# Attention products grouped by four key blocks with column halves, and an expert stage with one weight chain

**Profiler page.** The page is one execution under the profiler, slowest core; times in us unless marked ns, Lnnn a source line. Parts: engine busy times, 40 slices in busy tenths (PEclk is TensorE's granted clock), DMA queues, the critical chain, the costliest instruction groups (busy, mean ns, idle before and its releaser), DMA issues. The chain is left out here.

```text
span 4031.6 us, 41947 instructions; the slowest of 8 cores (3950.1 to 4031.6 us)
## 1 busy us (share of the span) xinstructions
PE 2655.0 (66%) x13472; PEld 1142.5 (28%) x13472; DVE 1314.2 (33%) x1939; ACT 1338.1 (33%) x1852; POOL 723.9 (18%) x637
## 2 busy tenths in 40 slices
PE   5999737899625329669489977302242424499999
PEld 2333213333112114234144433100010101233443
DVE  3344436455312201112012111476535345300111
ACT  3677625677512102112012211331332333322221
POOL 0000001333100514235245533000211110000000
PEclk9999968999867669889799988656676768699999
DMA  6100154100296494963942557520000003460111
GB/s 142 38 23 23 33 142 161 33 23 28 53 192 111 64 187 67 174 117 56 197 78 35 89 97 147 177 86 8 8 16 8 16 8 120 117 144 32 42 42 37
DMA packets 107937, 319.88 MB, mean 79 GB/s; under 512 B 51710, under 2 KB 52350, under 8 KB 96448
## 3 DMA queue, kind: packets, MB, share of 16 engines
q0 software_dynamic: 64000, 183.11, 25.3%
q1 hardware_dynamic: 43728, 134.07, 10.9%
HBM read 1176.96 MB, written 76.21 MB: 311 GB/s over the span
## 5 line engine op out<-in xcount | busy, mean ns | idle before, releaser
L1989 PE MATMUL C_pmm<-C_xk,C_wk 128*128 128x512 bf16 x256 | 76.9, 473 | 438.1 <-DMA C_wk<-c_wkT 438.1
L1514 PE MATMUL M_ps<-B_wsx,M_xT 128*128 128x512 bf16 x1280 | 298.8, 387 | 80.6 <-DMA B_wsx<-b_w,R_widx 77.2
L1582 DVE TENSOR_TENSOR M_gb<-M_sil,M_ps 128x512 bf16<-128x512 f32 x156 | 107.3, 688 | 695.4 <-PE M_ptg L1525 497.1
L1550 ACT ACTIVATE M_sil<-M_ps 128x512 f32<-128x512 f32 x156 | 93.2, 597 | 655.3 <-PE M_ps L1514 490.2
L391 ACT ACTIVATE B_E<-B_S 128x1024 bf16<-128x1024 f32 (+1 forms) x320 | 275.7, 898 | 79.1 <-PE B_S L349 74.4
L391 ACT ACTIVATE A_E<-A_S 128x1024 bf16<-128x1024 f32 (+1 forms) x320 | 277.0, 897 | 75.0 <-PE A_S L349 71.4
L1514 PE MATMUL M_ps<-B_wsy,M_xT 128*128 128x512 bf16 x1216 | 275.1, 379 | 0.0
L1840 PE MATMUL D_psi<-D_U,D_wi 128*128 128x512 bf16 x1024 | 245.1, 382 | 18.8 <-DMA D_wi<-d_wiT 18.8
L1856 PE MATMUL D_pso<-D_wo,D_inter 128*128 128x512 bf16 x1024 | 221.7, 379 | 0.0
L1556 ACT ACTIVATE M_gT<-M_ptg 128x512 bf16<-128x512 bf16 x156 | 93.1, 597 | 319.5 <-PE M_ptg L1525 315.8
L1514 PEld LDWEIGHTS M_ps<-B_wsx,M_xT 128*128 128x128 bf16 x1280 | 127.2, 100 | 240.2 <-issue 97.2
(11 more groups left out here) (296 smaller groups left out, 4359.5 us busy)
## 6 DMA issues: line engine op xcount, KB each, us to landing
xm<-J_x SPq DMA_DIRECT2D x48, 512.0 KB, 3.0
J_x<-xm SPq DMA_DIRECT2D x32, 512.0 KB, 5.3
H_x<-xin SPq DMA_DIRECT2D x16, 512.0 KB, 3.7
A_rb<-z_rcps SPq DMA_DIRECT2D x32, 256.0 KB, 3.8
J_x<-xin SPq DMA_DIRECT2D x16, 512.0 KB, 5.2
z_r<-J_ru SPq DMA_DIRECT2D x16, 512.0 KB, 2.7
B_rb<-z_rcps SPq DMA_DIRECT2D x32, 256.0 KB, 3.8
W_r<-z_r SPq DMA_DIRECT2D x16, 512.0 KB, 14.6
```

What stands on the lines that cost most here:

```text
L1514: mm = t.matmul(ps[s % 2][:], xT[:, dt * 128:(dt + 1) * 128], ws[p][:, o:o + CH], start=(dt == 0), stop=(dt == NDT - 1))
L1550: s.activation(out=sil[:], in_=ps1[k % 2][:], func=AF.Silu).then_inc(sil_done.h, 1)
L1582: v.tensor_tensor(out=gb[s % 2][:], in0=sil[:], in1=ps3[s % 2][:], op=ALU.mult).then_inc(g_done.h, 1)
L1989: mm = t.matmul(pmm[c % 2][:], w[:, di * 128:(di + 1) * 128], src[:, di * T + c * CH:di * T + (c + 1) * CH], start=(di == 0), stop=(di == ...
```

**Starting point.**

| what | value |
|---|---|
| time, median of 3 runs | 4025.04 us (4023.07 to 4029.44) |
| span of the profiled execution, slowest core (3) | 4031.6 us |
| spans of the 8 cores | 3950.1 to 4031.6 us |
| mean granted TensorE clock of the cores | 0.836 to 0.842 |
| TensorE busy | 2655.0 us (66%) |
| VectorE busy | 1314.2 us (33%) |
| ScalarE busy | 1338.1 us (33%) |
| GpSimd busy | 723.9 us (18%) |

**Computes.**

```python
x = x + ln(attn0(ln(x)))                       # 16 heads of 64, causal
# inside the second block of layer 0, x = ln(x)
probs = softmax(mask(q @ k.T * 64 ** -0.5))    # causal
x = x + (probs @ v) @ wo.T
h = rmsnorm(x)
rprobs = softmax(h @ gate_w.T)
topw, topi = top_k(rprobs, 2); topw /= topw.sum()
for e in range(8):
    g = silu(h @ w1[e].T) * (h @ w3[e].T)      # 1024 -> 2048
    out += (g @ w2[e].T) * wfull[:, e]         # 2048 -> 1024
x = x + out
# layer 1: a recurrence (wkv) and a feed-forward with LoRA experts; not touched
```

**Modification.** In attention the work of four key blocks is issued together. The values product no longer has a 65th column: it writes the two heads of a pair into the two column halves of the array, and so into partitions 0 to 63 and 64 to 127 of one PSUM bank. The denominators come from separate matmuls with a block of ones, 32 columns wide, at four column positions (two heads by two key blocks); they land in another bank, go out through two DRAM tensors, and are added before the reciprocal. Normalising is one operation for both heads in place of two. The projections' pieces move to even slots; values products stand at slots 4a + 5, sums at 4a + 7.

In the expert stage the blocks go in sorted order with one set of weights. A second area of the same size holds the next expert. Block number k of an expert gathers part k (of four) of the next expert's weights there, the last block all parts that are left. VectorE copies the weights of every block, part by part, from one of two places, chosen by a register: the second area where the expert changes, otherwise the working area itself, onto itself. The route stage computes the indices for that.

```diff
@@ -216,30 +221,34 @@
             if rope:
                 parts.append((len(self.units) - 1, NDT))
             for i, part in enumerate(parts):
-                slot = (j - 1) * PER + i * (PER - 4) // len(parts)
+                slot = (j - 1) * PER + 2 * (i * (PER // 2 - 2) // len(parts))
                 self.pieces.setdefault(slot, []).append(part)
             self.of_pair[j] = len(self.units)
         self.of_pair[0] = 0
-        self.values = {}
-        for n, (j, qc, kb) in enumerate(STEPS):
-            slot = n + LAG + 1 if kb == 0 and n > 0 else n + LAG
-            self.values.setdefault(slot, []).append(n)
-        for slot in self.values:
-            self.values[slot].sort()
-        self.last = len(STEPS) + LAG + 1
+        self.last = len(STEPS) + BATCH
+
+    def values(self, slot):
+        a = slot - 5
+        return a if a >= 0 and a % BATCH == 0 and a < len(STEPS) else None
+
+    def sums(self, slot):
+        a = slot - 7
+        return a if a >= 0 and a % BATCH == 0 and a < len(STEPS) else None
 
     def ended(self, slot, rope_part):
         want = NDT if rope_part else NDT - 1
         return [u for u, m in self.pieces.get(slot, []) if m == want]
 
-    def iterations(self, slot):
-        return [STEPS[n][0] * NCH + STEPS[n][1] for n in self.values.get(slot, [])
-                if STEPS[n][2] == 4 * STEPS[n][1] + 3]
-
-
-def ends(it):
+
+def ends(a):
+    
+    j, qc, kb = STEPS[a]
+    return j * NCH + qc if kb == 4 * qc else None
+
+
+def batches_until(it):
     j, qc = it // NCH, it % NCH
-    return j * PER + (4, 12, 24, 40)[qc]
+    return (j * PER + (4, 12, 24, 40)[qc]) // BATCH
...
-        un = [K.sb(es, f"{tag}_un{i}", [W1, 2 * CH], F32) for i in range(UNS)]
-        rb = [K.sb(es, f"{tag}_rb{i}", [HD, 2 * CH], F32) for i in range(2)]
-        rc = K.sb(es, tag + "_rc", [128, 32], F32)
+        un = [K.sb(es, f"{tag}_un{i}", [128, CH], F32) for i in range(UNS)]
+        sm = [K.sb(es, f"{tag}_sm{i}", [128, CH], F32) for i in range(2)]
+        rb = [K.sb(es, f"{tag}_rb{i}", [128, CH], F32) for i in range(2)]
+        rc = [K.sb(es, f"{tag}_rc{i}", [128, 32], F32) for i in range(2)]
+        ones = K.sb(es, tag + "_ones", [128, 32], BF16)
+        zeros = K.sb(es, tag + "_zeros", [128, 32], BF16)
...
-        O = [K.ps(es, f"{tag}_O{i}", [128, CH]) for i in range(2)]
+        O = K.ps(es, f"{tag}_O", [128, CH])
+        R = K.ps(es, f"{tag}_R", [128, CH])
...
             def _(y):
                 for j in range(PAIRS):
                     for it in range(4 * j, 4 * j + 4):
-                        y.wait_ge(*o_out(2 * it + 2))
-                        y.dma_start(out=sums[it:it + 1, :], in_=un[it % UNS][HD:W1, :]).then_inc(s_st.h, 16)
-                    y.wait_ge(*s_st(4 * j + 4))
-                    y.dma_start(out=rc[:], in_=sums[4 * j:4 * j + 4, :].rearrange("a (b c) -> (a b) c", c=32)
-                                ).then_inc(s_ld.h, 16)
+                        y.wait_ge(*r_out(it + 1))
+                        for r in range(2):
+                            y.dma_start(out=sums[r][it:it + 1, :].rearrange("a (h c) -> (a h) c", h=2),
+                                        in_=sm[it % 2][64 * r:64 * r + 64:32, :]).then_inc(s_st[it % 2].h, 16)
+                    for i in range(2):
+                        y.wait_ge(*s_st[i](4 * j + 4))
+                    for r in range(2):
+                        y.dma_start(out=rc[r][:], in_=sums[r][4 * j:4 * j + 4, :].rearrange(
+                                        "a (b c) -> (a b) c", c=32)).then_inc(s_ld.h, 16)
                     y.wait_ge(*rcp_done(j + 1))
-                    y.dma_start(out=rcps[4 * j:4 * j + 4, :].rearrange("a (b c) -> (a b) c", c=32), in_=rc[:]
+                    y.dma_start(out=rcps[4 * j:4 * j + 4, :].rearrange("a (b c) -> (a b) c", c=32), in_=rc[0][:]
                                 ).then_inc(r_st.h, 16)
                     y.wait_ge(*r_st(j + 1))
                     for it in range(4 * j, 4 * j + 4):
                         if it >= 2:
-                            y.wait_ge(*norm_done(2 * (it - 1)))
-                        y.dma_start(out=rb[it % 2][:], in_=rcps[it:it + 1, :].broadcast_to((HD, 2 * CH))
-                                    ).then_inc(rb_ld[it % 2].h, 16)
+                            y.wait_ge(*norm_done(it - 1))
+                        for hp in range(2):
+                            y.dma_start(out=rb[it % 2][64 * hp:64 * hp + 64, :],
+                                        in_=rcps[it:it + 1, hp * CH:(hp + 1) * CH].broadcast_to((HD, CH))
+                                        ).then_inc(rb_ld[it % 2].h, 16)
...
             @blk.tensor
             def _(t):
+                t.wait_ge(*one_set(2))
                 for n in range(plan.last):
                     if n < NSTEP:
                         j, qc, kb = STEPS[n]
@@ -366,27 +389,51 @@
                                       start=(m == 0), stop=(m == NDT - 1))
                         if m == NDT - 1:
                             mm.then_inc(pj_done.h, 1)
-                    for i in plan.values.get(n, ()):
-                        j, qc, kb = STEPS[i]
-                        it, c0 = j * NCH + qc, col_of(i)
-                        t.wait_ge(*ex_done(i + 1))
-                        if diagonal(i):
-                            t.wait_ge(*mask_done(DIAG[i + 1]))
-                        for hp in range(2):
-                            if kb == 0 and it > 0:
-                                t.wait_ge(*o_out(2 * it - 1 + hp))
-                            hb = (kb * nv + (2 * j + hp) // group) * W1
-                            mm = t.matmul(O[hp][0:W1, c0:CH], vaug[:, hb:hb + W1],
-                                          E[i % RING][:, hp * CH + c0:(hp + 1) * CH],
-                                          start=(kb == 0), stop=(kb == 4 * qc + 3))
+                    a = plan.values(n)
+                    if a is not None:
+                        j, qc, kb = STEPS[a]
+                        it, last = j * NCH + qc, 4 * qc + 3
+                        if kb == 0 and it > 0:
+                            t.wait_ge(*o_out(it))
+                        for i in range(a, a + BATCH):
+                            t.wait_ge(*ex_done(i + 1))
+                            if diagonal(i):
+                                t.wait_ge(*mask_done(DIAG[i + 1]))
+                            for hp in range(2):
+                                hb = ((kb + i - a) * nv + (2 * j + hp) // group) * HD
+                                c0 = col_of(i)
+                                mm = t.matmul(O[64 * hp:64 * hp + 64, c0:CH], vals[:, hb:hb + HD],
+                                              E[i % RING][:, hp * CH + c0:(hp + 1) * CH],
+                                              start=(kb + i - a == 0), stop=(kb + i - a == last),
+                                              tile_position=(0, 64 * hp))
                         mm.then_inc(av_done.h, 1)
+                    a = plan.sums(n)
+                    if a is not None:
+                        j, qc, kb = STEPS[a]
+                        it, last = j * NCH + qc, 4 * qc + 3
+                        if kb == 0 and it > 0:
+                            t.wait_ge(*r_out(it))
+                        if kb == 0 and qc == 0:
+                            for hp in range(2):
+                                t.matmul(R[64 + 32 * hp:96 + 32 * hp, :], zeros[:],
+                                         E[a % RING][:, hp * CH:(hp + 1) * CH],
+                                         start=True, stop=False, tile_position=(0, 64 + 32 * hp))
+                        for i in range(a, a + BATCH):
+                            r = (i - a) % 2
+                            c0 = col_of(i)
+                            for hp in range(2):
+                                p = 64 * r + 32 * hp
+                                mm = t.matmul(R[p:p + 32, c0:CH], ones[:], E[i % RING][:, hp * CH + c0:(hp + 1) * CH],
+                                              start=(kb + i - a < 2 and (r == 0 or qc > 0)),
+                                              stop=(kb + i - a >= last - 1), tile_position=(0, p))
+                        mm.then_inc(sum_done.h, 1)
...
                 for n in range(NSTEP):
                     c0 = col_of(n)
                     if n >= RING:
-                        s.wait_ge(*av_done(n - RING + 1))
+                        s.wait_ge(*sum_done((n - RING) // BATCH + 1))
...
                 def norm(it):
                     j, qc = it // NCH, it % NCH
-                    v.wait_ge(*rb_ld[it % 2](it // 2 + 1))
-                    for hp in range(2):
-                        v.tensor_tensor(out=attn_o[64 * hp:64 * hp + HD, j * T + qc * CH:j * T + (qc + 1) * CH],
-                                        in0=un[it % UNS][0:HD, hp * CH:(hp + 1) * CH],
-                                        in1=rb[it % 2][:, hp * CH:(hp + 1) * CH],
```

(243 more changed lines are left out.)

157 lines of the change are left out of this document (92 added, 65 removed).

**Predicted.** The prediction took TensorE's waits for expert weights and token rows, and in attention its waits for scores, as the loss to recover. 4025 us less 175 (expert stage) and 60 (attention) gave 3790 us, range 3690 to 3930.

**Outcome.** The edit saved 3.3% of the run time.

| | before | after |
|---|---|---|
| time, median of 4 runs | 4025.03 us (4023.07 to 4029.44) | 3893.61 us (lowest 3884.14) |
| ratio after to before | | 0.9665 (95% interval 0.9649 to 0.9681) |
| span of the profiled execution, slowest core | 4031.6 us (core 3) | 3894.9 us (core 4) |
| spans of the 8 cores | 3950.1 to 4031.6 us | 3819.6 to 3894.9 us |
| VectorE busy, slowest core | 1314.2 us | 1788.6 us |

The kernel is 131 us faster. The medians are over all executions, but ratios and intervals leave out those in which one die ran at a lower clock than the other, and of such an execution's trace only cores of the undisturbed die are read. Which core is the slowest depends on how its tokens fall on the experts, so what follows compares the same core, core 3, wherever the expert stage is concerned.

What follows compares the result with a forecast made beforehand.

Steps and rivals of the forecast that it cites:

- What bounds the kernel: Expert stage: TensorE busy 878 of 1153 us; the rest waiting, 77.2 us for weights, 180.0 us for rows queued behind them.
- its window of 1153 us: Expert stage: the time between TensorE's first and last gated blocks, with TensorE busy for 878 us of it.
- TensorE's full pace: Expert stage: 548 matmuls in 100 us at full clock, so the 4623 recorded matmuls would take about 845 us.
- I expect 210 of these 257 us back.: Expert stage: gathering weights in quarters, 3 MB at a time instead of 12.6 MB, recovers 210 us of TensorE's waits.
- The copies' size: Expert stage: VectorE copies 49,152 bf16 elements per partition each block in 15 us, just fitting under TensorE's 22 us.
- I allow 30 us for friction.: Expert stage: VectorE, nearly full, would hold up some gathers on GpSimd; 30 us taken off the gain.
- 5 for routing: Routing: longer arithmetic adds 5 us.
- Attention: Both attention stages: 0.1 us net less per step over 320 steps, about 30 us per stage, 60 us together.
- Column halves overlap: Attention: value matmuls in column halves overlap as row-tiled score matmuls do, taking 0.22 us less per step.
- the added sums: Attention: they cost 0.11 us more per step.
- The way to slower: Expert stage: copies at f32 rate, 29 us a block; stage about 1300 us, kernel about 4110 us; slower overall given 0.11.
- 175 us forecast: Expert stage: the net gain after waits recovered, friction and routing arithmetic.

**Why the prediction was right in direction and range, and where it failed.**

The kernel takes 3893.61 us, 131 us less than before, where 235 us less was forecast. With the attention part alone it took 57 us less than before. By the ratios, which make 135 us of the whole, the expert part brings the other 78 us, as much as the expert stage lost on the mean of the cores (1101 to 1023 us). The main cause is that TensorE waits less in that stage, 160 in place of 279 us on core 3, since the next expert's 12.6 MB no longer come in one burst when they are needed, but in quarters over the blocks before; no run parts the smaller pieces from their earlier start. What kept the gain at little over half of the forecast is that the gathers still cost 150 us: with every gather of the next expert's weights out of bounds, all copies kept, the kernel took 0.9292 of before instead of 0.9665.

- **What bounds the kernel.** The prediction put the expert stage's loss on waits for weights (77.2 us) and for rows queued behind them (180.0 us). That was read rightly, with some slips of size. 31 us of the 180.0 us lay ahead of the stage's first transposition of token rows and could not come back, and a further 49 us of waits for VectorE were not counted. And its window of 1153 us was not quite the stage, which took 1143 us. With no weights moving, the stage on the same core took 862 us, near the 845 us that it had worked out from TensorE's full pace (828 us for the matmuls of the stage itself, by the same working).
- **"I expect 210 of these 257 us back."** This step failed for the kernel as it is. TensorE's idle time in the stage fell by 119 us. The reason that was given, 3 MB at a time in place of 12.6, holds only where an expert has four blocks or more, as an expert's last block gathers all that is left. Leaving out just three of the 28 quarters on that core, those bunched behind an expert of one block, took 55 us off its stage. And the delay reached TensorE by a way that the prediction didn't see, through VectorE's ordered program: VectorE stood 88.9 us in all for token numbers that lay in the queue behind weights, with copies behind it. Converting them three steps later took the kernel to about 3860 us. The two overlap: 34.18 us of that wait lie in the bunch.
- **The copies' size.** Right: 2326 and 1219 ns, so 14.2 us a block against the 15 us forecast, and they fit under TensorE's 22 us a block. They ran at 3.7 elements a nanosecond, a little over twice the 1.7 of the f32 operation that the forecast started from (2048 elements in 1227 ns). The Trainium skill ("VectorE: DVE Perf Modes", section "Mode 4×_2P — both tricks at once") has four elements a cycle for such a copy, and the trace is in line with it as far as a rate per nanosecond can be.
- **"I allow 30 us for friction."** The kind was right, gathers held up on GpSimd, but the term was far too small: this is the largest miss of size on core 3, 87 us in place of 30. Copies cut to 256 columns gave back about 93 us of the kernel, and 87 us of that core's stage. The stage then took 948 us, 195 us less than before, and so near the 205 us that the forecast comes to without friction (210 less 5 for routing). What the prediction missed is that the two terms are not apart: the same full copies cost next to nothing when no weights moved. A reduction that keeps VectorE as busy, but reads one source an element at a time, gave back 68 of the 87 us, and GpSimd's gathers then lasted 999 in place of 1665 ns. So most of the price is probably GpSimd held up by the copies while transfers are late; that a copy moves weights through SBUF and a reduction doesn't was not tested by itself. The Trainium skill ("SBUF — State Buffer", section "Who interferes with whom") says that VectorE in a two-port mode locks GpSimd out of the ports that they share, and that an instruction with one SBUF input outside these modes does not; both runs agree, with 1665 against 999 ns.
- **The slowest core.** The forecast was worked out on core 3, whose expert stage was the longest, and took its gain for the kernel's. Core 3's span fell by 161 us (4031.6 to 3870.8 us). But core 4, whose stage had only 1084 us to begin with and gained 42 us, is now the slowest, with 3894.9 us: the last 24 us of core 3's gain do not show in the time.
- **Attention.** Forecast 60 us, measured 57 us with that part alone (interval 47 to 66 us; the traces' stages give 48 us). Column halves overlap: eight value matmuls took 1.05 us where four took 1.03 before. That is 0.25 us less a step where 0.22 was forecast, and the added sums cost 0.61 us for four steps, 0.15 us a step, where 0.11 was forecast. Both terms were low, and the net 0.1 us a step came out because they offset each other.
- **The way to slower.** Copies at the f32 rate, 29 us a block: ruled out by their 14.2 us.

The expert stage's miss, 175 us forecast and 78 us measured, is thus made of 30 us by which the mean core gained less than core 3, and on core 3 of friction above all (57 of 67 us, the shortened copies taken as the measure). Which part of the 118 us that the regular quarters still cost on core 3 is the transfer rate itself, and which the order of the small transfers among them in the one queue that all share, is open; it wasn't tried.

**What to carry to other kernels.**

When a transfer is split into parts, look at the case in which the parts bunch, and at every small transfer that shares its queue: here three quarters of 28, bunched, cost a third of all that the gathers cost (55 of 173 us). An engine's wait for something small and not yet needed delays all that stands behind it in its program; moving such a wait later is worth a look before any large change (here 47 us for two lines). The full-rate copies were cheap in VectorE's time (14.2 us a block), but dear beside gathers that GpSimd had to issue in the same stretch. And a forecast for a kernel on several cores has to look at the core that will be the slowest afterwards.

**What the runs showed of the hardware.**

- GpSimd's instruction for an indirect gather of weights lasted 999 ns beside short copies or reductions, and 1665 and 1630 ns (two kinds, means) beside full-rate copies that fill a little over half of VectorE's time (539 of 1035 us). With no weights moving and the same copies it lasted 2005 and 1410 ns. The scatter with addition went from 1616 to 2618 ns.
- That hold-up cost next to nothing while no weights moved (TensorE busy 843.60 of 862 us), although GpSimd was then busy for 735 us of the 862. While weights moved, what a reduction saves over a copy was 68 us of core 3's stage (66 us on the mean of cores 0 to 3).
- TensorE's granted clock was 1.00 in the stage without waits, 0.92 with them, and 0.59 in the 30 us in which it had 2.44 us of work (1.00 is the level of 2.4 GHz, 0.50 that of 1.2 GHz). Of the 173 us between these two stages about 31 us is slower matmuls, not waiting (874.80 against 843.60 us busy).
- A copy of bf16 from SBUF to SBUF, its source's place taken from a register, ran at 3.7 elements a nanosecond on each partition (8192 in 2326 ns, 4096 in 1219 ns).
